# Opening stage of an eight-core graph-attention kernel: load queues, adjacency conversion and row maxima in a new order

### What does this kernel compute?

```
mask = adj + eye > 0
for l in range(3):
    si, sj = x @ attn_w[l, :256], x @ attn_w[l, 256:]
    scores = leaky_relu(si[:, None] + sj[None, :] + attn_b[l], 0.2)
    attn = softmax(where(mask, scores, -inf))
    h = layernorm(x + attn @ x, g1[l], beta1[l])
    x = layernorm(h + gelu(h @ W1[l] + b1[l]) @ W2[l] + b2[l], g2[l], beta2[l])
```

### What does the change do?

Three small loads (`attn_row`, `ident`, `attn_bias`) move from SyncE's queue to ScalarE's, ahead of everything else there, and `ident` gets a semaphore of its own. ScalarE's first table load no longer waits for `ident`. ScalarE converts adjacency tiles 4 to 7 in one go before it copies the score row, and only one of the two halves of that row is copied. GpSimd does all own-edge products of tiles 4 to 7 in one go, then masks half A, and then waits for the affine rows and adds b2. VectorE's eight row maxima of tiles 4 to 7 are spread over six steps of the scores of half A, and the guard of B stands behind tile 6 of A instead of tile 4. The broadcast and the H copy of half B stand later too.

```diff
@@ SyncE
-            sp.dma_start(X[:, 0:UR, 0:D], rows_of(x, 0, UR)).then_inc(x_loaded[0], 16)
-            sp.dma_start(attn_row[:, 0:1], attn_rows[0:1].partition_broadcast(P)).then_inc(attn_row_in, 16)
-            sp.dma_start(X[:, UR:NT, 0:D], rows_of(x, UR, UR)).then_inc(x_loaded[1], 16)
-            sp.dma_start(ident[:], eye).then_inc(attn_in, 16)
-            sp.dma_start(attn_bias[:], attn_b.partition_broadcast(P)).then_inc(attn_in, 16)
+            for half in range(HALVES):
+                sp.dma_start(X[:, half * UR:(half + 1) * UR, 0:D], rows_of(x, half * UR, UR)).then_inc(x_loaded[half], 16)
@@ GpSimd
-            pool.wait_ge(attn_in, 2 * 16)
+            pool.wait_ge(ident_in, 16)
...
-            for it in range(UR, UR + 2):
+            for it in range(UR, NT):
                 own_edge(it)
-
-            pool.wait_ge(rows_in, 2 * 16)
-            for i in range(L):
-                ins = pool.tensor_tensor(row_s[:, i, 1], row_s[:, i, 1], h[:, i], ALU.add)
-            ins.then_inc(b2_added, 1)
-            own_edge(UR + 2)
             for l in range(L):
                 A, B = HALVES * l, HALVES * l + 1
                 for t in range(UR if l else 0, NT):
                     mask(A, t)
-                    if l == 0 and t == 1:
-                        own_edge(UR + 3)
+                if l == 0:
+                    pool.wait_ge(rows_in, 2 * 16)
+                    for i in range(L):
+                        ins = pool.tensor_tensor(row_s[:, i, 1], row_s[:, i, 1], h[:, i], ALU.add)
+                    ins.then_inc(b2_added, 1)
@@ VectorE
-                copied = it in LATE_ROWS[l] and (l == 0 or half == 0)
+                copied = it in LATE_ROWS[l] and half == 0
...
+            LATER_MAX = ((), ((0, 4),), ((0, 5),), ((1, 4),), ((1, 5),), ((0, 6), (0, 7)), ((1, 6), (1, 7)), ())
...
+            dve.memset(tick_in[:], 0.0).then_inc(far_set, 1)
...
                         if t <= UR:
                             normalise(UR + t - 1)
-
-                            for it in (UR + (t - 1) // 2 * 2, UR + (t - 1) // 2 * 2 + 1):
-                                row_max(l, (t - 1) % 2, it)
-                        if t == UR:
+                        for half, it in LATER_MAX[t]:
+                            row_max(l, half, it)
+                        if t == UR + 2:
                             guard(B)
@@ ScalarE
-                act.activation(act_tick[:], ident[:, 0:1], function).then_inc(table_loaded, 1)
+                act.activation(act_tick[:], tick_in[:], function).then_inc(table_loaded, 1)
...
-            act.wait_ge(attn_in, 2 * 16)
+            act.dma_start(attn_row[:, 0:1], attn_rows[0:1].partition_broadcast(P)).then_inc(attn_row_in, 16)
+            act.dma_start(ident[:], eye).then_inc(ident_in, 16)
+            act.dma_start(attn_bias[:], attn_b.partition_broadcast(P)).then_inc(attn_in, 16)
+            act.wait_ge(far_set, 2)
             table(ACT.Exp)
-            act.wait_ge(far_set, 1)
             for it in range(UR):
                 neighbours(it)
             for it in range(UR):
                 neighbours_turned(it)
-            for it in range(2):
-                neighbours(UR + it)
-            for half in range(HALVES):
-                copy_s(0, half)
+            for it in range(UR, NT):
+                neighbours(it)
+            copy_s(0, 0)
...
-                    if t == (UR, NT - 2, NT - 2)[l]:
+                    if t == (NT - 1, NT - 2, NT - 2)[l]:
                         copy_h(B)
-                    if l == 0 and t < 2:
-                        neighbours(UR + 2 + t)
@@ TensorE
-            pe.wait_ge(attn_in, 2 * 16)
+            pe.wait_ge(ident_in, 16)
...
-                    if t == (UR - 1, NT - 3, NT - 3)[l]:
+                    if t == (NT - 2, NT - 3, NT - 3)[l]:
                         broadcast(B)
```

More of the change, by code:

```diff
@@ L114, in adj_ffn_kernel @@
         act_tick = sb("act_tick", [P, 1])
+        tick_in = sb("tick_in", [P, 1])
         far_col = sb("far_col", [P, 1])
@@ L145, in adj_ffn_kernel @@
         attn_in = sem("attn_in")
+        ident_in = sem("ident_in")
         attn_row_in = sem("attn_row_in")
@@ L469, in row_max @@
                     dve.wait_ge(nbr_ready, it + 1)
-                copied = it in LATE_ROWS[l] and (l == 0 or half == 0)
+                copied = it in LATE_ROWS[l] and half == 0
                 if copied:
-                    dve.wait_ge(s_copied, l + HALVES if l else half + 1)
+                    dve.wait_ge(s_copied, l + 1)
                 dve.wait_ge(s_done, l * HALVES + half + 1)
@@ L724, in _ @@
             need(step(start_scores(0, 0, UR)))
-            dve.wait_ge(attn_in, 2 * 16)
+            dve.wait_ge(attn_in, 16)
             columns(0, 0)
@@ L1170, in aggregate @@
                 if half == t == 0 and agg[r] is s_bank[0]:
-                    pe.wait_ge(s_copied, l + HALVES if l else 1)
+                    pe.wait_ge(s_copied, l + 1)
                 if near and t == UR:
```

### Where does the old version spend its time?

The page is one execution under the profiler, slowest core; times in us unless marked ns, Lnnn a source line. Parts: engine busy times, 40 slices in busy tenths (PEclk is TensorE's granted clock), DMA queues, the critical chain, the costliest instruction groups (busy, mean ns, idle before and its releaser), DMA issues. The chain is left out here.

```text
span 381.3 us, 5365 instructions; the slowest of 8 cores (374.7 to 381.3 us)
## 1 busy us (share of the span) xinstructions
PE 317.3 (83%) x1776; PEld 219.1 (57%) x1776; DVE 304.2 (80%) x776; ACT 211.1 (55%) x334; POOL 211.8 (56%) x299
## 2 busy tenths in 40 slices
PE   0355899779899698989799969898969899899996
PEld 0343788427547576754564757675447386355485
DVE  2876798899999988978999998897896867774521
ACT  1392569367374337667527433766732873765842
POOL 1372584298515756739951575677998962920000
PEclk9999999999999879999899987999989999999999
DMA  5899500311110000011311000300050000000101
GB/s 143 306 239 284 153 2 3 111 60 52 55 56 2 0 0 3 0 57 28 138 57 56 2 0 0 111 2 0 26 196 0 3 1 2 1 2 0 47 10 55
DMA packets 12843, 21.54 MB, mean 56 GB/s; under 512 B 1424, under 2 KB 9744, under 8 KB 12688
## 3 DMA queue, kind: packets, MB, share of 16 engines
q1 hardware_dynamic: 12816, 21.21, 17.6%
HBM read 20.15 MB, written 1.05 MB: 56 GB/s over the span
## 5 line engine op out<-in xcount | busy, mean ns | idle before, releaser
L1222 PE MATMUL work<-inT,w1s 128*128 128x512 f16 x384 | 88.4, 380 | 13.4 <-ACT hid L956 7.5
L1180 PE MATMUL agg<-X,prob 128*128 128x257 f32 x288 | 76.5, 422 | 4.0 <-ACT prob L931 3.8
L1246 PE MATMUL ff<-w2s,prob 128*128 128x256 f16 x576 | 69.3, 279 | 8.8 <-DVE prob L584 8.2
L1222 PEld LDWEIGHTS work<-inT,w1s 128*128 128x128 f16 x384 | 35.8, 98 | 63.4 <-ACT hid L956 17.0
L1180 PEld LDWEIGHTS agg<-X,prob 128*128 128x128 f32 x288 | 59.4, 213 | 16.3 <-ACT prob L931 7.0
L1246 PEld LDWEIGHTS ff<-w2s,prob 128*128 128x128 f16 x576 | 56.6, 100 | 20.3 <-DVE prob L584 11.1
L956 ACT ACTIVATE hid<-work,bias1s 128x512 f32<-128x512 f32 x64 | 43.5, 682 | 31.5 <-PE work L1222 16.0
L317 POOL TENSOR_TENSOR prob<-prob,nbr_t 128x512 f32<-128x512 f32 x40 | 48.3, 1232 | 19.5 <-DVE prob L525 19.5
L584 DVE TENSOR_TENSOR prob<-hid,prob 128x512 f16<-128x512 f32 x64 | 53.2, 845 | 6.3 <-ACT prob L962 6.0
L886 ACT ACTIVATE h<-h,shift,rstd 128x256 f32<-128x256 f32 x48 | 27.7, 594 | 48.7 <-DVE shift L449 48.7
L300 POOL TENSOR_TENSOR var_e<-mv,eps_row 128x1 f32<-128x1 f32 (+1 forms) x66 | 19.4, 294 | 60.4 <-DVE mv L565 24.5
(11 more groups left out here) (131 smaller groups left out, 492.8 us busy)
## 6 DMA issues: line engine op xcount, KB each, us to landing
chunk<-in_w SPq DMA_DIRECT2D x20, 512.0 KB, 3.3
prob<-in_adj SPq DMA_DIRECT2D x8, 512.0 KB, 10.4
row_s<-in_rows SPq DMA_DIRECT2D x1, 1536.0 KB, 21.6
X<-in_x SPq DMA_DIRECT2D x2, 512.0 KB, 7.0
nbr<-in_x SPq DMA_DIRECT2D x1, 1024.0 KB, 5.2
attn_row<-in_attn_rows SPq DMA_DIRECT2D x1, 512.0 KB, 6.3
out<-nbr_t SPq DMA_DIRECT2D x2, 256.0 KB, 2.1
out<-nbr_t SPq DMA_DIRECT2D x4, 128.0 KB, 1.9
```

The lines of the kernel that those rows point to most:

```text
L1180: ins = pe.matmul(sum_bank[half][r][:, 0:D + 1], prob[:, 1 - half, t, r * P:(r + 1) * P], X[:, t, :], start=(t == 0 or bool(near) and t == ...
L1222: ins = pe.matmul(work[k % 2][:, 0:U], w1s[:, slot, i, d, k * P:(k + 1) * P], inT[:, half, j, d], start=(d == 0 and i + j == 0), stop=(d = ...
L1246: ins = pe.matmul(ff[r % 2][:, 0:D], hid[:, k, i, r * P:(r + 1) * P], w2s[:, slot, j, k], start=(k == 0 and i + j == 0), stop=(k == KH - 1 ...
```

### How fast was the old version?

| what | value |
|---|---|
| median of 3 runs (lowest to highest) | 381.73 us (381.42 to 383.21) |
| span of the profiled execution, slowest core | 381.3 us |
| spans of the 8 cores | 374.7 to 381.3 us |
| busy over the span: TensorE, VectorE, ScalarE, GpSimd | 83%, 80%, 55%, 56% |
| L317 mask on GpSimd, mean of 40 | 1232 ns |
| L931 exponential on ScalarE, mean of 48 | 716 ns |
| L265 load of `row_s`, 1536 KB, issue to landing | 21.6 us |

### Did it help?

| | before | after |
|---|---|---|
| median of 20 runs | 383.15 us | 384.16 us |
| span of the profiled execution, slowest core | 381.3 us (core 6) | 381.3 us (core 4) |
| spans of the 8 cores | 374.7 to 381.3 us | 376.8 to 381.3 us |

The two spans are equal because the profiled execution of the kernel after is one of its shorter ones: over the runs of this ratio its slowest core took 382.3 us on the mean.

A forecast was written before the change was run, and what follows sets the result against it. VectorE was taken to set the opening stage's pace; 4.83 us of waits removed, less 1.4, 0.3 and 0.4 us, gave some 2.7 us: 381.7 - 2.7 = 379.0, perhaps 0.3 less by shorter contention; predicted 378.7 us, range 375.8 to 382.3.

The forecast's parts named there:

- VectorE is busy from 6 us on: Opening stage: the first row maxima gain nothing from the change, whatever the adjacency does; no gain counted.
- The two waits for GpSimd: VectorE's row maxima of tiles 6 and 7 wait 3.05 and 1.78 us; the change removes both, 4.83 us.
- The late H of half B: ScalarE's copy of H for the second half stands behind the first half's last exponential; costs 0.4 us more.
- the 1.4 us counted for two tiles ahead of the guard: Two score tiles now come ahead of the second guard, 0.69 us each, together costing 1.4 us.
- The four conversions: ScalarE converts four adjacency tiles instead of two before the first H copy; costs 0.3 us, as the adjacency arrives earlier.
- The sum: The second half's scores, which begin at 49.72 us, should begin some 2.7 us earlier, after all gains and losses.
- this shift reaches the end: Nothing after the opening stage is changed, so most of the 2.7 us shift was to reach the kernel's end.
- The rival named in the prediction: GpSimd's masks slow all eight row maxima by 0.94 us: 4.7 us lost, 384.0 us; slower by over 0.5%: chance 0.10.

### Why was the prediction wrong?

- **The main cause: x arrives late.** The prediction let the first row maxima stand where they were, since "VectorE is busy from 6 us on". That took x's arrival as fixed. With the small loads on ScalarE's queue, the first half of x starts VectorE at 9.2 us instead of 5.3 on the mean of the cores (10.62 against 6.15 on the slowest), and the guard of half A (the bounds that VectorE makes from the first row maxima) comes 2.3 us later (26.41 against 23.53 us on the slowest, 2.9). With the three loads back on SyncE's queue and all else of the change kept, x was on time and the ratio to the kernel before was 0.9960 (0.9940 to 0.9979) instead of 1.0034; with the loads moved and the middle of the stage left as it was, it was 1.0035 (1.0020 to 1.0050).
- **It is not the earlier adjacency.** Held back until x had landed, the adjacency left x as late (8.4 to 10.2 us); with the small loads held back instead, x started VectorE at 4.3 to 6.2 us. With attn_row alone back on SyncE's queue it was 5.0 to 7.3 us, so attn_row, 256 of 322 KB, is most of it. Between 2 and 8 us ScalarE's queue held 47% of the DMA engines' time, and SyncE's queue moved 0.64 MB instead of 1.18. The Trainium skill, page "DMA: Bandwidth & Descriptors", section "Issuing engines are not separate DMA queues", says that transfers issued by different engines run on the same 16 DMA engines and interleave, and that a second issuing engine saves only the time of the issue. The trace agrees: the two queues shared the 16 engines, 47.0% and 39.4% of their time, and what the move saved was issue time, the adjacency's first issue coming 3.6 us earlier (1.78 against 5.36 us).
- **The two waits for GpSimd: right, but those of one core.** The prediction removed 3.05 and 1.78 us by taking the last own-edge products out from behind the b2 addition, which waited 8.99 us for its rows. Both are gone, and from the first scores of A to the guard of B the slowest core took 14.9 us instead of 19.4, with two more score tiles in it. But over the 8 cores of the kernel before, VectorE's waits for GpSimd between the two guards came to 1.6 to 6.1 us, 3.0 on the mean, where the sum took the slowest core's 4.83.
- **The late H of half B was mis-sized.** The prediction counted 0.4 us because ScalarE copies H behind the last exponential of half A. The mechanism is right, the size is not: VectorE waits 3.05 us for half B's H against 0.42 (3.0 against 0.3 on the mean of the cores). Behind the guard of B only one score tile of half A is left to fill the wait, where there were three, so the 1.4 us counted for two tiles ahead of the guard come back as part of this wait: together 1.8 us were forecast and 2.6 measured. TensorE's broadcast of H, now behind the aggregation of tile 6, adds little: the last exponential ends at 49.33 us and the copy starts at 49.63, 0.30 us later, and on five of the 8 cores it starts at once.
- **The four conversions were mis-sized.** "0.3 us" for converting four tiles ahead of the first H copy measured 1.0 us (guard A to first scores: 4.84 against 3.87 us; 0.7 on the mean). The reason given, that the adjacency arrives earlier, failed: its first issue came 3.6 us earlier, but ScalarE's first conversion started at 17.38 us instead of 14.66 (14.2 instead of 13.7 on the mean).
- **The sum.** On the slowest core, from guard A to the first scores of B: 23.92 us after (50.33 - 26.41), 26.19 before (49.72 - 23.53), so 2.3 us were gained where 2.7 were forecast, and the late start cost 2.9. On the mean of the 8 cores the same stretch took 23.4 us instead of 24.6: only 1.2 us were gained, and the late start cost 2.3. Half B's scores thus begin 1.1 us later on the mean, near the 1.3 us by the ratio of all runs. That this shift reaches the end was right: the 8 spans are 0.8 us longer on the mean.
- **The rival named in the prediction**, row maxima slowed by GpSimd's masks, did not come about: two took 1.63 us where three had. The maxima of the second half read PSUM instead of a copy in SBUF and took 0.74 us. By its own terms this rival comes to 383.7 us (379.0 + 4.7), not 384.0, and that the measured 384.16 us lies so near is chance.
- **What stays open:** where the 0.4% with the loads put back is made, and how much of the rest a better order would give. Putting two conversions later as well brought the guard of B 2 us forward, half B's scores 0.9 us, and the time nowhere (ratio 0.9967, 0.9951 to 0.9983); there VectorE waited 4.69 us on the slowest core for half B's H. A kernel with the broadcast and the copy of H ahead of half A's last exponential was not tried. And one run does not fit: with the adjacency held back until x had landed, x was as late, and yet the ratio was 0.9978 (0.9954 to 1.0002). On the mean of its cores it was slower than the kernel before (379.5 against 378.9 us), and only its slowest core was faster (381.7 against 382.4); why is not known.

### What carries over to other kernels?

A load that moves to another engine's queue no longer stands behind the loads that matter: here it ran beside them and took their DMA time. Before moving one, look at what the first busy engine waits for, and keep that transfer ahead of the rest. A gain in the middle of an in-order chain is counted only up to the next instruction that stands behind other work on its engine, here ScalarE's copy of H behind the last exponential. And a wait is read on all cores before it is put into a sum: here it was 4.83 us on the slowest core and 3.0 on the mean.

### What did the runs show of the hardware?

- The small loads cost DMA time out of proportion to their size. In 2 to 8 us of the kernel after, ScalarE's queue moved 0.28 MB in 47.0% of the DMA engines' time and SyncE's 0.64 MB in 39.4%; by these shares of 6 us that is 10.1 and 3.7 us of all 16 engines per MB. That attn_row is one row sent to all 128 partitions may be why; no run tells.
- With attn_row back between the halves of x, the second half's statistics began at 10.5 to 11.2 us on the even cores and 14.1 to 14.8 us on the odd ones.
